# Tables rounded through several PSUM banks at once, one-hots a table ahead, and one field looked up for one more pair

**Profile.** The page is one execution under the profiler, slowest core; times in us unless marked ns, Lnnn a source line. Parts: engine busy times, 40 slices in busy tenths (PEclk is TensorE's granted clock), DMA queues, the critical chain, the costliest instruction groups (busy, mean ns, idle before and its releaser), DMA issues.

```text
span 360.8 us, 8580 instructions
## 1 busy us (share of the span) xinstructions
PE 344.9 (96%) x3602; PEld 296.0 (82%) x3602; DVE 248.1 (69%) x256; ACT 178.1 (49%) x355; POOL 256.0 (71%) x278
## 2 busy tenths in 40 slices
PE   6967889999999999999999999999999999999997
PEld 5967788778888788777887888888887888898886
DVE  7899879995769674796757937496757949433120
ACT  1997647334543445333463354543463354554553
POOL 5777777777777777777777777777777777777320
PEclk9999999999999999999999999999999999999999
DMA  5992933432125321343113512144113412242210
GB/s 182 365 343 72 279 99 92 134 84 67 53 75 151 81 55 51 96 134 80 55 53 101 138 55 54 56 131 119 55 53 99 114 51 55 59 112 55 64 25 2
DMA packets 22096, 36.03 MB, mean 100 GB/s; under 512 B 6808, under 2 KB 15210, under 8 KB 22058
## 3 DMA queue, kind: packets, MB, share of 16 engines
q0 software_dynamic: 8704, 17.62, 18.0%
q1 hardware_dynamic: 13354, 17.86, 16.2%
HBM read 32.32 MB, written 0.01 MB: 90 GB/s over the span
## 4 chain that ended last, share of the span: by engine, by line
PE 83%; DVE 7%; issue 5%; DMA 3%; ACT 1%; SPq 1%; DVEq 0%
PE x_bank L723 18%; PE x_bank L728 16%; PE g_bank L771 15%; PE x_bank L802 10%; PE t_bank L743 7%; PE x_bank L817 7%; PE x_bank L790 4%; DMA table_raw<-tbl 3%; DVE onehot L518 3%; DVE table_lo L507 2%; DVE blocks L532 1%; PE t_bank L817 1%; PE g_bank L723 1%; PE g_bank L728 1%; PE x_bank L823 1%
## 5 line engine op out<-in xcount | busy, mean ns | idle before, releaser
L479 POOL DMA_INDIRECT rows<-tbl,index x268 | 253.3, 945 | 83.0 <-issue 79.2
L518 DVE TENSOR_TENSOR onehot<-ids,row_number 128x2048 fp32r<-128x2048 int16 (+3 forms) x85 | 179.5, 2170 | 14.3 <-PE x_bank L728 12.7
L723 PE MATMUL x_bank<-onehot,table_hi 128*128 128x512 f32 (+1 forms) x370 | 87.4, 364 | 6.8 <-DVE onehot L518 2.9
L646 ACT ACTIVATE features<-x_bank 128x512 f32<-128x512 f32 (+1 forms) x43 | 40.1, 932 | 87.0 <-PE x_bank L728 82.2
L728 PE MATMUL x_bank<-onehot,table_lo 128*128 128x512 f32 (+1 forms) x370 | 82.6, 351 | 0.0
L532 DVE COPY blocks<-g_bank 26x208 f32<-26x208 f32 x128 | 46.6, 364 | 50.3 <-PE g_bank L771 41.0
L723 PEld LDWEIGHTS x_bank<-onehot,table_hi 128*128 128x128 f32 x370 | 58.4, 189 | 21.9 <-issue 6.4
L728 PEld LDWEIGHTS x_bank<-onehot,table_lo 128*128 128x128 f32 x370 | 61.4, 189 | 9.8
L771 PEld LDWEIGHTS g_bank<-features 128*58 128x58 f32 x2048 | 57.7, 133 | 9.0 <-issue 4.3
L771 PE MATMUL g_bank<-features 128*58 128x52 f32 x2048 | 61.3, 217 | 2.4 <-ACT features L594 1.5
L606 ACT ACTIVATE blocks<-g_bank 26x208 f32<-26x208 f32 x128 | 43.3, 338 | 23.9 <-PE g_bank L771 21.3
(11 more groups left out here) (50 smaller groups left out, 128.5 us busy)
## 6 DMA issues: line engine op xcount, KB each, us to landing
ids<-ids_onehot SPq DMA_DIRECT2D x36, 128.0 KB, 3.2
rows<-tbl,index POOLq DMA_INDIRECT x268, 3.0
table_raw<-tbl SPq DMA_DIRECT2D x6, 512.0 KB, 12.4
table_raw<-tbl SPq DMA_DIRECT2D x4, 640.0 KB, 11.8
dense_feature<-dense_t SPq DMA_DIRECT2D x8, 128.0 KB, 2.8
dense<-dense_t SPq DMA_DIRECT2D x8, 128.0 KB, 2.5
w1z<-w_pairs SPq DMA_DIRECT2D x1, 768.0 KB, 5.0
z<-blocks SPq DMA_DIRECT2D x7, 78.0 KB
```

Source lines behind the costliest of these rows:

```text
L479: pool.indirect_dma_start(out=rows[u][:, n, :], out_offset=None, in_=tables[GATHER_FIELDS[n]], in_offset=bass.IndirectOffsetOnAxis(ap=inde ...
L518: dve.tensor_tensor(onehot[c % ONEHOT_SLOTS][0:KROWS, 0:blocks_made * width].rearrange("p (t c) -> p t c", c=width), ids[0:KROWS, col:end_ ...
L646: act.activation(slots[:, at:at + SHIFT * len(pairs) - SHIFT + 1:SHIFT, :], lookup_sums(s, i).rearrange("d (h c) -> d h c", c=PAIR), ACT.C ...
L723: pe.matmul(sums, table_hi[k][0:KROWS, kt, :], onehot_block(c, kt), start=kt == 0, stop=False)
```

**Starting point.**

- time, median of 3: 362.95 us (362.59 to 363.09)
- the profiled execution's own time: 362.56 us
- its span in the trace: 360.8 us
- TensorE matmul busy: 344.9 us (96%)
- VectorE busy: 248.1 us (69%)
- ScalarE busy: 178.1 us (49%)
- GpSimd busy: 256.0 us (71%)
- granted TensorE clock: 1.0 of full speed in every slice

**Reference program.**

```python
e = jnp.stack([tbl_0[ids[:, 0]], tbl_1[ids[:, 1]], ..., tbl_25[ids[:, 25]]], axis=1)   # 2048 x 26 x 128
combined = jnp.concatenate([dense_output[:, None, :], e], axis=1)                     # 2048 x 27 x 128
interactions = jnp.einsum('bfd,bgd->bfg', combined, combined)
iu, ju = jnp.triu_indices(27, k=1)
z = jnp.concatenate([dense_output, interactions[:, iu, ju]], axis=1)
h = jnp.concatenate([z, dense_output], axis=1)
h = jnp.maximum(h @ W_top1 + b_top1, 0.0)       # 607 -> 512
h = jnp.maximum(h @ W_top2 + b_top2, 0.0)       # 512 -> 256
y = h @ W_top3                                  # 256 -> 1
```

**Change tried.** The rounded tables are staged over two or three PSUM banks by one instruction each, instead of one for each bank, and VectorE's subtractions follow them part by part (11 in place of 21 for the nine tables). VectorE makes the one-hot of table k + 2 behind the subtraction of table k. The transposes of pair 0's first tile go through a single PSUM bank and stand one lookup earlier. The first ids and table 0 are loaded from ScalarE's queue instead of SyncE's. TensorE runs 10 warm-up products instead of 16. Field 11 is looked up for pair 5 too, and its two gathers and transposes there are gone.

```diff
@@ -35,7 +35,7 @@
 SLOT_PITCH = 32
 TILE, PAIR = 128, 256
 PAIRS = BATCH // PAIR
-EXTRA_PAIRS = (3, 4)
+EXTRA_PAIRS = (3, 4, 5)
 J = 4
 GROUPS = TILE // J
 
@@ -67,7 +67,7 @@
 
 EARLY = 2
 
-WARM_UP = 16
+WARM_UP = 10
 NEIGHBOURS = FEATURES - 1
 
 HALVES = 2
@@ -107,7 +107,7 @@
     [(k, (2, 3)) for k in EVEN_FIRST],
     [(k, (4, 3)) for k in ODD_FIRST] + [(K1H, (4, 3))],
     [(k, (4, 5)) for k in EVEN_FIRST],
-    [(k, (6, 5)) for k in ODD_FIRST],
+    [(k, (6, 5)) for k in ODD_FIRST] + [(K1H, (5,))],
     [(k, (6, 7)) for k in EVEN_FIRST],
     [(k, (7,)) for k in ODD_FIRST],
 )
@@ -180,8 +180,8 @@
 
 def groups_after(s, i):
 
-    late = groups(s) - lookups(s)
-    return range(max(i + late, 0) if i else 0, max(i + late + 1, 0))
+    late = groups(s) - lookups(s) + (s == 0)
+    return range(max(i + late, 0) if i else 0, min(max(i + late + 1, 0), groups(s)))
 
 
 def first_slot(s):
@@ -241,8 +241,11 @@
 
         w1ab = hidden1[:, :, :].rearrange("p m c -> p (m c)").rearrange("p (a n) -> p a n", a=2)
 
-        t_bank = [ctx.enter_context(nc.psum_tensor(f"t_bank{i}", [128, GRP, TILE], f32)) for i in range(TBANKS)]
-        g_bank = [ctx.enter_context(nc.psum_tensor(f"g_bank{i}", [128, 512], f32)) for i in range(2)]
+
+        t_banks = ctx.enter_context(nc.psum_tensor("t_banks", [128, TBANKS, 512], f32))
+        g_banks = ctx.enter_context(nc.psum_tensor("g_banks", [128, 2, 512], f32))
+        t_bank = [t_banks[:, i, :].rearrange("p (f c) -> p f c", c=TILE) for i in range(TBANKS)]
+        g_bank = [g_banks[:, i, :] for i in range(2)]
         x_bank = [ctx.enter_context(nc.psum_tensor(f"x_bank{i}", [128, 512], f32)) for i in range(2)]
 
 
@@ -262,28 +265,30 @@
 
 
 
-        STAGED_KT = 512 // D
-        part_at = [(k, begin) for k in range(NTABLES) for begin in range(0, KTS[k], STAGED_KT)]
+
+
+
+        all_t = t_banks[:, :, :].rearrange("p b c -> p (b c)")
+        last_t = t_banks[:, 1:TBANKS, :].rearrange("p b c -> p (b c)")
+        all_g = g_banks[:, :, :].rearrange("p b c -> p (b c)")
+        PARTS = [(0, 0, 10, all_t), (1, 0, 8, all_g), (2, 0, 8, all_g), (3, 0, 10, all_t), (4, 0, 8, all_g),
+                 (5, 0, 8, last_t), (6, 0, 8, all_g), (6, 8, 10, None), (7, 0, 8, last_t),
+                 (8, 0, 4, g_bank[0]), (8, 4, 8, g_bank[1]), (K1H, 0, 8, all_g), (K1H, 8, 10, None)]
+
+        FREED_BY = {2: 1, 3: 0, 4: 2, 5: 3, 6: 4, 7: 5, 8: 6}
 
         def parts_of(k):
-            return [(n, begin, min(begin + STAGED_KT, KTS[k])) for n, (of, begin) in enumerate(part_at) if of == k]
+            return [(n, begin, end) for n, (of, begin, end, _) in enumerate(PARTS) if of == k]
 
         def parts_split(k):
             return parts_of(k)[-1][0] + 1
 
-
-
-        first_banks = [0, 1, 4, 2, 3] * 2
-        bank_of = first_banks + [(0, 1, 4)[i % 3] for i in range(parts_split(K1H - 1) - len(first_banks))] + [0, 1]
-        STAGED = len(bank_of)
-
-        def staged_before(n):
-            return max((m for m in range(n) if bank_of[m] == bank_of[n]), default=None)
-
-        def staged_hi(n, kt):
-            if bank_of[n] < 2:
-                return g_bank[bank_of[n]][0:KROWS, 0:kt * D].rearrange("p (t d) -> p t d", d=D)
-            return t_bank[bank_of[n] - 2][0:KROWS, 0:kt, :]
+        def parts_staged(n):
+            return sum(place is not None for _, _, _, place in PARTS[0:n + 1])
+
+        def staged_hi(n):
+            _, begin, end, place = PARTS[n]
+            return place[0:KROWS, 0:(end - begin) * D].rearrange("p (t d) -> p t d", d=D)
 
         def lookup_sums(s, i):
 
@@ -302,7 +307,7 @@
             return onehot[c % ONEHOT_SLOTS][0:KROWS, width * (kt - begin):width * (kt - begin + 1)]
 
         def transpose_banks(s, u):
-            return TBANKS - 1 if s == 0 and u == 0 else TBANKS
+            return 1 if s == 0 and u == 0 else TBANKS
 
         def numbers(kt):
             begin = sum(n for n in KT_OF if n < kt)
@@ -381,7 +386,6 @@
                     load_ids(n)
 
             sp.dma_start(index[:, 0:1, :], ids_gather[:, 0:1, :]).then_inc(index_loaded[0], 16)
-            load_ids(0)
             load_ids(1)
             sp.sem_inc(y_stored, 16)
 
@@ -396,7 +400,7 @@
             def load_dense(pair):
                 sp.dma_start(dense[:, :], dense_t[:, bass.ds(pair * PAIR, PAIR)]).then_inc(dense_loaded, 16)
 
-            for k in range(K1H):
+            for k in range(1, K1H):
                 load_table(k)
                 if k in (1, 3, 5):
                     load_ids((k + 3) // 2)
@@ -498,9 +502,9 @@
             def split_table(k):
 
                 for n, begin, end in parts_of(k):
-                    if n < STAGED:
-                        dve.wait_ge(hi_staged, n + 1)
-                        hi = staged_hi(n, end - begin)
+                    if PARTS[n][3] is not None:
+                        dve.wait_ge(hi_staged, parts_staged(n))
+                        hi = staged_hi(n)
                     else:
                         dve.wait_ge(table_hi_ready, k + 1)
                         hi = table_hi[k][:, begin:end, :].bitcast(f32)
@@ -558,12 +562,14 @@
                     dve.wait_ge(w1ab_loaded, 16)
                     dve.tensor_tensor(w1d[:, :], w1ab[:, 0, :], w1ab[:, 1, :], ALU.add).then_inc(w1d_ready, 1)
 
+
             for k in range(ONEHOT_SLOTS):
                 make_onehot(k)
-            for k in range(K1H):
-                if k >= ONEHOT_SLOTS:
-                    make_onehot(k)
+            split_table(0)
+            for k in range(1, K1H):
                 split_table(k)
+                if k + 2 < K1H:
+                    make_onehot(k + 2)
             make_onehot(chunks_of_pair(1)[0])
             for s in range(PAIRS):
                 step(s)
@@ -575,15 +581,14 @@
                 act.wait_ge(table_loaded[k], 16)
                 act.activation(table_hi[k][0:KROWS, :, :], table_raw[k][:, :, :], ACT.Copy).then_inc(table_hi_ready, 1)
                 act.wait_ge(table_hi_ready, k + 1)
+                if k == K1H:
+                    act.wait_ge(gram_copied[0], 2 * GBANKS)
+                elif k in FREED_BY:
+                    act.wait_ge(table_split, parts_split(FREED_BY[k]))
                 for n, begin, end in parts_of(k):
-                    if n >= STAGED:
-                        break
-                    if k == K1H:
-                        act.wait_ge(gram_copied[0], 2 * GBANKS)
-                    elif staged_before(n) is not None:
-                        act.wait_ge(table_split, staged_before(n) + 1)
-                    act.activation(staged_hi(n, end - begin), table_hi[k][0:KROWS, begin:end, :].bitcast(f32),
-                                   ACT.Copy).then_inc(hi_staged, 1)
+                    if PARTS[n][3] is not None:
+                        act.activation(staged_hi(n), table_hi[k][0:KROWS, begin:end, :].bitcast(f32),
+                                       ACT.Copy).then_inc(hi_staged, 1)
 
             def copy_transposes(s, u, some):
                 for g in some:
@@ -679,6 +684,10 @@
                 if first:
                     act.wait_ge(tail_weights_loaded, 64)
 
+
+            act.dma_start(ids[:, 0:PAIR], ids_onehot[0:1, 0:PAIR].broadcast_to([128, PAIR])).then_inc(ids_loaded[0], 16)
+            act.dma_start(table_raw[0][:, :, :], tables[TABLE_FIELDS[0]].rearrange("(p t) d -> p t d", t=KTS[0])
+                          ).then_inc(table_loaded[0], 16)
             for k in range(ONEHOT_SLOTS):
                 round_table(k)
             for k in range(K1H):
@@ -687,8 +696,7 @@
                     round_table(k + ONEHOT_SLOTS)
                 if k == 5:
                     place_dense(0)
-                if k >= K1H - NGRP:
-                    copy_transposes(0, 0, range(k - (K1H - NGRP), k - (K1H - NGRP) + 1))
+                copy_transposes(0, 0, groups_after(0, k))
             for s in range(PAIRS):
                 step(s)
```

**After the run.** The kernel now needs 0.76% more time.

The changed kernel takes 365.73 us, the median of 6 runs (364.85 to 366.14), against 362.88 us for the kernel before (6 runs, 362.28 to 363.09). The ratio is 1.0076, with a 95% interval of [1.0061, 1.0092]: 2.85 us slower. The profiled execution took 365.91 us; its span is 364.1 us (before: 360.8).

A forecast was written before the change was run, and what follows sets the result against it. VectorE was taken to bound the kernel before 40 us, TensorE past 60 us. From 362.95 us, less 2.6 gained in the opening, plus 2.2 for the sixth pair's lookup, it predicted 362.5 us, range 361.0 to 364.1.

The forecast's parts named there:

- TensorE sets the pace past 60 us, so matmul work added there lengthens the run: Middle of the kernel: TensorE is busy 39.89 us of each 40, so added matmul work lengthens the run.
- The size of the lookup, 2.2 us: Sixth pair: ten blocks take 1.20 us in each half on TensorE, 2.4 for both, less two transposes at 0.11.
- its one-hot fits in VectorE's idle time: Sixth pair's lookup: VectorE makes the added one-hot in time it otherwise spends idle.
- The opening's gain of 2.6 us: Before the Gram products: four savings sum to 2.8 us, less 0.2 for what will not line up.
- fewer and longer subtractions: Opening, VectorE: a fixed 0.07 us estimated per subtraction; ten fewer give 0.7 us.
- should come some 0.6 us sooner: Opening: ids that landed at 4.31 us come earlier when issued from ScalarE ahead of the queue of loads.
- The wait ahead of an early subtraction: Opening: the 1.36 us wait before table 1's subtraction shrinks by about 1.0 us, as ScalarE starts earlier.
- The end of the opening: Last table: its one-hot no longer precedes the subtraction; with the first product already done, about 0.5 us less.
- GpSimd keeps 2.5 us ahead, so that the opening's gain is not lost there: Last transposes: two gathers fewer, at 1.25 us each, keep GpSimd 2.5 us ahead, preserving the opening's gain.
- The way to slower that was named: Behind the opening: only some 0.6 us of its gain is left against the 2.2; about 364.5 us; slower 0.23.
- Its other half: Behind the opening: the second tile's gathers land only around 47 us, part of why its gain is lost.

**Why the prediction was wrong.**

362.5 us were forecast, from 2.6 us gained in the opening and 2.2 lost on the new lookup; 365.7 were measured. The main cause of the loss is the lookup of the tenth field for the sixth pair: put into the kernel before alone, it gives 365.34 us against 362.48, 2.86 us slower, as much as the whole change (2.85). The opening, which was to pay for it, gained nothing: the changed kernel leaves it 0.4 us late.

- "TensorE sets the pace past 60 us, so matmul work added there lengthens the run": right. In the traces of the kernel before and after, the distance between the Gram products (the dot products of a tile's features) on either side of the lookup grew from 24.56 to 27.58 us, and every other stretch past the opening kept its length within 0.11 us.
- The size of the lookup, 2.2 us: too small. The stretch it stands in grew by 3.0 us, and the next one gave 0.11 back, so it cost 2.9. Its twenty matmuls take nearly the expected time (2.47 us from first to last, against 2.4). The step "its one-hot fits in VectorE's idle time" failed, in what it put at nothing: VectorE has idle time in the average over a pair, but not in the lookup phase, where it makes one-hot after one-hot without a pause (14.4 us of them before, 17.2 after). The new one-hot itself was in time. But one lookup more moved the transposes back from behind the first lookup, where they had given VectorE time, and TensorE then waited three times for the one-hots of the lookups ahead of the new one. With the lookup in the kernel before and its transposes one lookup earlier the stretch took 27.13 us instead of 27.56: 0.43 of the 3.0 us were such waits.
- The opening's gain of 2.6 us: it did not come, and by the trace the changed kernel leaves the opening 0.4 us late. One of its four terms held: fewer and longer subtractions were to give 0.7 us, and from start to end the subtractions of the nine tables take 11.7 us instead of 12.5. Three terms failed.
  - The ids "should come some 0.6 us sooner" from ScalarE's queue. They were issued sooner and landed 0.96 us later (5.27 against 4.31), and the first gather started 2.9 us later. The load of table 0 (640 KB) now starts at 1.17 us in a queue of its own, beside the small loads, where it used to be issued behind them at 2.21. The load of the next table moved up with it, to 1.76 us from about 2.6. With the changed kernel's ids and table 0 back in SyncE's queue the ids landed at 4.52 and the first gather started at 2.77, and the second tile's Gram products came 1.8 us earlier, 1.3 before those of the kernel before; the median time of 365.03 us is not clearly below 365.73. Both loads were moved together, so which of them did it is not shown. The Trainium skill, in "DMA: Bandwidth & Descriptors", section "Queues, rings and completion order", says that each DMA engine takes packets in turn from the queues that have work. The trace agrees so far as the small loads landed late beside a large one in a second queue; it does not show the packets' order.
  - The wait ahead of an early subtraction was to shrink by 1.0 us. It went, and VectorE instead waited 1.53 us for TensorE before the fourth one-hot: TensorE ran out of warm-up products, sat idle for 3.6 us until the first whole-table subtraction was done, and then worked at a granted clock of 0.52 of full speed. With 16 warm-up products the clock stayed at 1.0, the wait of 1.53 was 0.48 and the first Gram products came 1.2 us earlier, but only 0.3 of that was left at the second ones, and the total did not improve (366.25 us). The Trainium skill, in "TensorE: Matmul & The Clock Gate", section "Part 1: The HAM clock gate", says that the rate follows how busy the engine has been; the trace agrees, with 1.40 us of work in the 5 us ahead of the slow window.
  - The end of the opening was to gain 0.5 us, since the last table's first product is already done. It was not done. TensorE waits 2.2 us in all for ScalarE to empty the single bank of the transposes. VectorE's last subtraction ends at 39.48 and TensorE starts the last table's first product only at 39.70; ScalarE takes the sums at 41.90, a lag of 2.4 us where it was 1.1. That the single bank is the reason is read from these waits; a two-bank version was not tried.
- "GpSimd keeps 2.5 us ahead, so that the opening's gain is not lost there": right as to what the gathers do. Without the sixth pair's lookup the changed kernel took 367.13 us (363.89 to 367.42), and in the one execution traced TensorE waits 2.48 us for a gather in the last pair. Without that lookup and with the loads in their old queue it took 364.06 us, although the opening then really was 1.05 us faster: TensorE waited 1.94 us for a gather in the last pair and ran at a lower clock behind the wait. The new lookup does remove these waits. It costs 2.9 us to do so, and the opening had no time left over for it to save. So the lookup is what the loss consists of, and leaving it out alone would not have made the changed kernel faster than the kernel before.
- The way to slower that was named, the opening's gain lost right behind it, about 364.5 us, had the right sign for another reason: there was no gain to lose, and nothing was lost to a saturated VectorE between 60 and 80 us, where the lateness stayed at 0.4 to 0.5 us. Its other half, the second tile's gathers at around 47 us, did bind once: with 16 warm-up products the second tile's transposes wait for a gather until 46.98 us, and behind it only 0.3 of the 1.2 us gained are left.

Not settled: why the stretch between the first and the second Gram products is 9.6 us in the new opening and 10.7 in the old. The old one has a wait of 0.92 us in its second tile's transposes, for which the profile names no releaser; late gathers behind the loads of weights are a guess. In the three traces with the old opening this wait ends at 46.94 to 47.16 us, while the first Gram products start anywhere from 40.59 to 41.04.

Also open is what the low clock in the opening costs in all. Within the changed kernel the execution at a mean clock of 1.0 took 364.85 us and the three at 0.991 took 365.91 to 366.14, but with 16 warm-up products and the clock at 1.0 in all four the times were 365.54 to 366.86.

**What to carry to other kernels.**

An engine's idle share over a whole period says nothing of the phase in which new work for it falls: look at the windows of that phase, and at what gave it time there. Where a second engine that never rests (here 268 gathers at 1.25 us) ends just ahead of the first one's need, a gain elsewhere is worth only the slack between the two, and relieving the second one pays only if the relief costs the first less than the gain. A large load that is issued earlier, from a queue of its own, can delay the small ones that everything waits for, even if none of them is issued later.

**What was not expected of the hardware.**

- A wait of 1.94 or 2.48 us near the end cost another 1.5 us: the granted clock was 0.73 or 0.69 in the window behind it, and eight matmuls took 3.34 to 3.45 us instead of 1.89. With the lookup left out and the loads put back, TensorE was 1.2 us earlier up to the last pair, and 2.5 us late at the last Gram products; in the medians this kernel is 1.2 us slower (364.06 against 362.82 us).
- The first ids, issued at 0.73 us instead of 1.21, landed at 5.27 instead of 4.31. The first gather's indices, issued at 0.74 us in the same queue in both kernels, landed 2.9 us later.
